# Joining the setup of a latent stage's first two batches, projecting half of the queries earlier, copying some keys later, and loading 4 MB of weights inside the last batch of the stage before

## The edit

- Batches of stage 1: `late_queries` moves from inside the cross-attention to before it, behind the transposes of the next batch's rows. In its old place in the attention stands `next_keys`, half of the next batch's keys (chunks 0 to 3) in PSUM bank `psO[:, 0]`, copied by VectorE; the other half (chunks 4 to 7) stays behind the attention, copied by ScalarE. In the last batch the queries stay late. VectorE's routing pieces, one of its copies in the self-attention and GpSimd's scatters are shifted to fit.
- Last batch of stage 1: the 4 MB of `wqL`, `wkvL` and `woL` are issued once VectorE has done its copy after `V2_JOB`, and no longer behind the batch.
- Entry of stage 3: the fetches of batch 2 are put between the pieces of batch 1's context rows and latents on GpSimd (`entry`); VectorE copies values before it adds rows of batch 0, and adds the rows of batch 1 between copies, earlier than before. `weights1(0)` and `weights1(1)` are issued after the context loads of stage 3.
- The double normalisation of the latents takes one inverse root of `var * (1 + eps) + eps * eps` instead of two inverse roots in a row.

```diff
@@ -26,6 +26,7 @@
 EPS = 1e-5
+EPS_TWICE, GAIN_TWICE = EPS * EPS / (1.0 + EPS), 64.0 * (1.0 + EPS)
@@ -282,11 +283,11 @@
-        def inverse_root_column(engine, note, chain, y, var, t, v):
+        def inverse_root_column(engine, note, chain, y, var, t, v, eps=EPS, gain=64.0):
             for i in range(1, 3):
-                note(engine.tensor_scalar(v[:, i:i + 1], var, EPS, 64.0 / 4 ** i, ALU.add, ALU.mult))
-            chain(engine.tensor_scalar(v[:, 0:1], var, EPS, 64.0, ALU.add, ALU.mult))
+                note(engine.tensor_scalar(v[:, i:i + 1], var, eps, gain / 4 ** i, ALU.add, ALU.mult))
+            chain(engine.tensor_scalar(v[:, 0:1], var, eps, gain, ALU.add, ALU.mult))
@@ -382,7 +383,7 @@
         ACT_JOBS, DVE_JOBS, R1_JOB, V2_JOB, R2_JOB = 16, 16, 4, 6, 10
-        SCATTER_JOBS = (0, 8, 9, 11, 12, 13, 14, 15)
+        SCATTER_JOBS = (0, 9, 10, 11, 12, 13, 14, 15)
@@ -476,6 +477,10 @@
             store_turned(B - 2)
+            sp.wait_ge(dve_evac, JOBS_BEFORE + DVE_JOBS * (B - 1) + V2_JOB + 1)
+            sp.dma_start(wqL, a["wqL"].rearrange("(c p) n -> p c n", p=P)).then_inc(wL_in, 16)
+            sp.dma_start(wkvL, a["wkvL"].rearrange("(c p) n -> p c n", p=P)).then_inc(wL_in, 16)
+            sp.dma_start(woL, a["woL"].rearrange("(c p) n -> p c n", p=P)).then_inc(wL_in, 16)
@@ -541,14 +546,7 @@
-            sp.dma_start(wqL, a["wqL"].rearrange("(c p) n -> p c n", p=P)).then_inc(wL_in, 16)
-            sp.dma_start(wkvL, a["wkvL"].rearrange("(c p) n -> p c n", p=P)).then_inc(wL_in, 16)
-            sp.dma_start(woL, a["woL"].rearrange("(c p) n -> p c n", p=P)).then_inc(wL_in, 16)
             experts0(L0E, S0)
-            sp.wait_ge(S0.y_full, L0E.NBLK + 1)
-            weights1(0)
-            weights1(1)
             def context_of(b):
@@ -568,6 +566,9 @@
                 store_rows1(b - 3)
+            sp.wait_ge(S0.y_full, L0E.NBLK + 1)
+            weights1(0)
+            weights1(1)
@@ -640,11 +641,13 @@
-            def context_rows(b, done=None):
+            def context_rows(b, done=None, between=None):
...
                 for c in range(NS):
+                    if between:
+                        between(c)
@@ -690,13 +693,13 @@
                     scatter_tile(b - 1)
-                    scatters_behind(b, 1, 2)
+                    scatters_behind(b, 1, 1)
...
                 if not first and not last:
-                    scatters_behind(b, 3, 5)
+                    scatters_behind(b, 2, 6)
@@ -784,31 +787,37 @@
-            def fetch0(b, reuse):
+            def fetch_slots(b, reuse):
...
                 wait_apart(pool, S0.staged, B + b)
+            def fetch_piece(k):
+                nc.gpsimd.indirect_dma_start(
+                    out=yk[:, k, :], out_offset=None, in_=ydram[0],
+                    in_offset=bass.IndirectOffsetOnAxis(ap=st8[:, 0, k:k + 1], axis=0)).then_inc(S0.yk_in[0], 16)
+            def fetch0(b, reuse):
+                fetch_slots(b, reuse)
                 for k in range(L0E.K):
-                    nc.gpsimd.indirect_dma_start(
-                        out=yk[:, k, :], out_offset=None, in_=ydram[0],
-                        in_offset=bass.IndirectOffsetOnAxis(ap=st8[:, 0, k:k + 1], axis=0)).then_inc(S0.yk_in[0], 16)
-            def latents(b):
+                    fetch_piece(k)
+            def latents(b, between=None):
                 wait_apart(pool, lat_stats, b + 1)
-                var, r1, r2, left = cmv[0:T, 3, 1:2], ry[0:T, 3:4], ry[0:T, 1:2], ry[0:T, 0:1]
-                inverse_root_column(nc.gpsimd, note, chain, r1, var, rt[0:T, 0:1], ve[0:T, 0:3])
-                chain(nc.gpsimd.tensor_tensor(left, var, r1, ALU.mult))
-                chain(nc.gpsimd.tensor_tensor(left, left, r1, ALU.mult))
+                r = ry[0:T, 2:3]
...
                 nc.gpsimd.tensor_tensor(latn[:], xb, cmv[0:T, 3, 0:1].broadcast_to([T, D]), ALU.subtract)
-                inverse_root_column(nc.gpsimd, note, chain, r2, left, rt[0:T, 0:1], ve[0:T, 0:3])
-                chain(nc.gpsimd.tensor_tensor(ry[0:T, 2:3], r1, r2, ALU.mult))
-                nc.gpsimd.tensor_tensor(latn[:], latn[:], ry[0:T, 2:3].broadcast_to([T, D]), ALU.mult).then_inc(lat_ready, 1)
+                if between:
+                    between(NS)
+                inverse_root_column(nc.gpsimd, note, chain, r, cmv[0:T, 3, 1:2], rt[0:T, 0:1], ve[0:T, 0:3], EPS_TWICE,
+                                    GAIN_TWICE)
+                nc.gpsimd.tensor_tensor(latn[:], latn[:], r.broadcast_to([T, D]), ALU.mult).then_inc(lat_ready, 1)
             def normalise1(r, reuse=True):
@@ -835,10 +844,22 @@
+            def fetch_some(i):
+                for k in range(2 * i, 2 * i + 2):
+                    fetch_piece(k)
+            def entry():
+                fetch0(1, True)
+                fetch_slots(2, True)
+                context_rows(1, between=fetch_some)
+                latents(1, fetch_some)
+                context_rows(2)
             def batchL(b, turned, routed):
-                if not isinstance(b, int) or b:
-                    latents(b)
+                latents(b)
@@ -846,10 +867,11 @@
-            for b in range(4):
-                batchL(b, max(0, b - 1), max(0, b - 2))
+            entry()
+            for b in range(2, 4):
+                batchL(b, b - 1, b - 2)
             with pool.Fori(4, B - 1) as b:
-                step.enter(b - 4, 49)
+                step.enter(b - 4, 36)
@@ -1163,12 +1185,14 @@
                 project_T(wq2, hT2, 512, 4, psO[:, 1, :]).then_inc(dve_full, 1)
-                return {PAIRS // 2: (dve_evac, dve.now())}, {}
-            def ranked_queries(r):
-                tile_ranks(r)
-                return late_queries()
+                return {PAIRS // 2: (dve_evac, dve.now())}
+            def next_keys():
+                pe.wait_ge(act_evac, act.now())
+                dve.next()
+                project_T(wk1, hT1, 0, 4, psO[:, 0, :]).then_inc(dve_full, 1)
+                return {0: (dve_evac, dve.now())}
             def batch(b, begin, last):
@@ -1191,15 +1215,30 @@
                     transpose_h(hn1)
-                pe.wait_ge(act_evac, q2_done)
-                banks = held(1, 1) if not last else held(0, 1)
+                if last:
+                    pe.wait_ge(act_evac, q2_done)
+                    banks = held(0, 1)
+                    second = None
+                else:
+                    a, d = act.now(), dve.now()
+                    banks = {act.turn: (act_evac, a), 2 + dve.turn: (dve_evac, d)}
+                    second = late_queries()
+                    pe.wait_ge(act_evac, a - 1)
+                    pe.wait_ge(dve_evac, d - 1)
...
                     banks["T"] = (S0.ranks_read, b)
-                attention(FIRST, qT2, kT2, v2, S, SC, spreadA, banks, None if last else lambda side: half_qk(wq1, "q1", side),
-                          late_queries if begin else lambda: ranked_queries(b - 1))
+                def late():
+                    if not begin:
+                        tile_ranks(b - 1)
+                    if last:
+                        return late_queries(), {}
+                    return second, next_keys()
+                attention(FIRST, qT2, kT2, v2, S, SC, spreadA, banks, None if last else lambda side: half_qk(wq1, "q1", side), late)
                 if not last:
-                    for side in range(2):
-                        half_qk(wk1, "k1", side)
+                    project_T(wk1, hT1, 512, 4, bank_for_act()).then_inc(act_full, 1)
@@ -1764,7 +1803,7 @@
                     copy4(qT1[:, 0:4, :], QSCALE)
-                    copy4(kT1[:, 0:4, :])
+                    copy4(kT1[:, 4:8, :])
@@ -2115,7 +2154,7 @@
-            def attention(order, keys, size, spread, between=None, late=None):
+            def attention(order, keys, size, spread, between=None, late=None, behind=None):
@@ -2140,6 +2179,8 @@
                 invert_half(spread, 1, unit.now())
+                if behind:
+                    behind()
...
             def late_queries():
@@ -2147,6 +2188,12 @@
                                         ALU.mult).then_inc(dve_evac, 1)
+            def next_keys():
+                dve.wait_ge(dve_full, jobs.next())
+                nc.vector.tensor_copy(kT1[:, 0:4, :], psO[:, 0, 0:4 * T].rearrange("p (j t) -> p j t",
+                                                                                 j=4)).then_inc(dve_evac, 1)
             def copy4(dst, scale=None):
@@ -2242,16 +2289,19 @@
-            def routed_queries(r):
-                places(r)
-                slots(r, 0)
-                slots(r, 1)
+            def queries_and_keys(r, last):
+                if r is not None:
+                    places(r)
                 late_queries()
+                if r is not None:
+                    slots(r, 0)
+                if not last:
+                    next_keys()
             def route_piece(r, k, behind):
```

(34 more changed lines are left out.)

## The program it belongs to

```python
# layer 0: adaLN, self-attention, adaLN, cross-attention to the context, adaLN, GLU; 16 heads of 64
h1 = adaln(x, t, norm1_w, norm1_b)
x = mha(h1, h1, attn1_wq, attn1_wk, attn1_wv, attn1_wo, attn1_bo) + x
h2 = adaln(x, t, norm2_w, norm2_b)
x = mha(h2, context, attn2_wq, attn2_wk, attn2_wv, attn2_wo, attn2_bo) + x
h3 = adaln(x, t, norm3_w, norm3_b)
x = glu_ff(h3, ff_w1, ff_b1, ff_w2, ff_b2) + x
# layer 0, second half, on the normalised x: 64 experts, 8 chosen for every token, and a shared one
top_scores, top_idx = jax.lax.top_k(sigmoid(hidden_states @ router_w), 8)
routed = einsum('bsei,eih->bsh', silu(gate_out) * up_out * router_mask[..., None], expert_down_k)
x = x + shared + routed
# layer 1: the normalised x are the latents; they attend to the context and to themselves
x_ = layer_norm(context, ln1_w, ln1_b)
lat = layer_norm(latents, ln2_w, ln2_b) * (1.0 + scale[:, None, :]) + shift[:, None, :]
kv = concatenate((x_, lat), axis=-2) @ Wkv.T
out = attention(lat @ Wq.T, kv) @ Wo.T
# layer 1, second half: 8 experts, one chosen for every token
```

## Where the time went without the edit

| what | value |
|---|---|
| median of 3 runs | 2773.25 us (2772.94 to 2776.93) |
| time of the profiled execution | 2777.12 us |
| its span | 2775.0 us, 61020 instructions |
| TensorE matmul busy | 2649.2 us (95%) |
| TensorE weight load busy | 1838.3 us (66%) |
| VectorE busy | 1515.7 us (55%) |
| ScalarE busy | 1101.0 us (40%) |
| GpSimd busy | 903.2 us (33%) |
| mean DMA rate | 52 GB/s |

### Profiler output for the unedited kernel

One profiled execution on the slowest core, in us unless ns is written; L12 is line 12 of the kernel. 1 busy time (PEld: TensorE's weight loads), 2 busy tenths in 40 slices (PEclk: granted clock), 3 DMA queues, 4 the chain that ended last, 5 costly groups with the idle time before them and its releaser, 6 DMA issues. The chain is left out here.

```text
span 2775.0 us, 61020 instructions
## 1 busy us (share of the span) xinstructions
PE 2649.2 (95%) x18023; PEld 1838.3 (66%) x18024; DVE 1515.7 (55%) x4435; ACT 1101.0 (40%) x2902; POOL 903.2 (33%) x1743
## 2 busy tenths in 40 slices
PE   8999999999999999998899988999999999999698
PEld 5777776777777767775566645665666665656597
DVE  4555555555555555555666645655556655554332
ACT  2443444334434443343366623443334433334222
POOL 2121112222211222221455526444444344440343
PEclk9999999999999999999899999999999999999799
DMA  7000000000000000002588841000010000100351
GB/s 243 4 9 7 9 9 9 9 9 3 7 7 9 9 9 9 9 4 99 173 255 254 198 127 38 26 22 22 22 39 27 22 22 22 30 18 5 99 179 26
DMA packets 87780, 145.65 MB, mean 52 GB/s; under 512 B 22418, under 2 KB 64399, under 8 KB 86176
## 3 DMA queue, kind: packets, MB, share of 16 engines
q1 hardware_dynamic: 44320, 84.85, 9.6%
q0 software_dynamic: 20848, 41.09, 5.7%
q10 hardware_dynamic: 22544, 18.89, 2.0%
HBM read 116.17 MB, written 29.51 MB: 53 GB/s over the span
## 5 line engine op out<-in xcount | busy, mean ns | idle before, releaser
L1037 PE MATMUL psG<-W,ctxT 128*125 128x512 f32 (+2 forms) x896 | 406.8, 597 | 4.8 <-DVE v L2754 4.8
L1031 PE MATMUL psG<-ctxT,W 128*128 128x375 f32 (+1 forms) x1024 | 385.6, 524 | 2.8 <-ACT ctxT L1910 1.5
L1031 PEld LDWEIGHTS psG<-ctxT,W 128*128 128x128 f32 x1024 | 189.3, 190 | 161.3 <-issue 106.7
L1678 ACT ACTIVATE probs<-psG,nmax 112x375 f32<-112x375 f32 (+1 forms) x384 | 233.1, 618 | 147.2 <-DVE nmax L2126 147.2
L1037 PEld LDWEIGHTS psG<-W,ctxT 128*125 128x125 f32 (+2 forms) x896 | 160.8, 187 | 180.6 <-issue 170.2
L1025 PEld LDWEIGHTS psG<-hT,W 128*128 128x128 f32 x2304 | 267.3, 194 | 17.1 <-ACT hT L1709 14.8
L1025 PE MATMUL psG<-hT,W 128*128 128x112 f32 x2304 | 272.2, 278 | 1.9 <-ACT hT L1709 1.9
L2126 DVE TENSOR_REDUCE nmax<-psG 112x1 f32<-112x375 f32 (+1 forms) x384 | 208.6, 599 | 64.3 <-PE psG L966 60.2
L664 POOL DMA_INDIRECT slot_table<-stt,st x120 | 114.1, 951 | 340.7 <-DVE qT L2155 124.3
L991 PEld LDWEIGHTS psO<-probsT,v 125*64 125x64 f32 (+2 forms) x3584 | 173.3, 137 | 65.2 <-issue 61.1
L991 PE MATMUL psO<-probsT,v 125*64 125x112 f32 (+2 forms) x3584 | 200.5, 263 | 0.0
(11 more groups left out here) (428 smaller groups left out, 4704.3 us busy)
## 6 DMA issues: line engine op xcount, KB each, us to landing
W<-in_ew SPq DMA_DIRECT2D x64, 384.0 KB, 4.3
expert_rows<-W ACTq DMA_DIRECT2D x144, 128.0 KB
W<-in_ew SPq DMA_DIRECT2D x8, 2048.0 KB, 8.3
ctxT<-in_ctxT SPq DMA_DIRECT2D x16, 375.0 KB, 3.1
kT<-in_ctx SPq DMA_DIRECT2D x16, 375.0 KB
normed_rows<-hrow SPq DMA_DIRECT2D x32, 112.0 KB, 1.9
W<-normed_rows,ids POOLq DMA_INDIRECT x144
slot_table<-stt,st POOLq DMA_INDIRECT x136, 2.1
```

The source lines that it names most:

```text
L1031: mm = nc.tensor.matmul(bank[:, 0:n], wt[:, c, n0 + j * P:n0 + (j + 1) * P], src[:, c, 0:n], start=(c == 0), stop=(c == DC - 1))
L1037: mm = nc.tensor.matmul(bank[0:kn, 0:512], src[:, c, k0:k0 + kn], wt[:, c, n0 + half * 512:n0 + (half + 1) * 512], start=(c == 0), stop=(c ...
L1678: nc.scalar.activation(probs[:, 2 * (u % 2) + i, 0:keys], pair_bank(order, scores_slot(u), i)[0:T, 0:keys], ACT.Exp, bias=nmax[:, h:h + 1] ...
```

## A guess before measuring

The prediction took TensorE to bound the kernel in stage 1 and the latent stage, so only its idle time could be won. It summed 17 + 12 + 1 = 30 us, to 2743 us, with 2733 to 2757 as the range.

## Timing with the edit

Run time went down by 1.4%.

| | before | after |
|---|---|---|
| median | 2773.66 us (2772.94 to 2776.93, 4 runs) | 2735.49 us (2732.84 to 2737.04, 4 runs) |
| ratio | | 0.9859, 95% interval 0.9842 to 0.9876 |
| span of the profiled execution | 2775.0 us | 2733.4 us |

The account below looks back on a forecast made before the run.

Parts of the forecast that it names:

- the term of 12 us: Entry of the latent stage: shorter VectorE chain, batch 1's adds moved and the full clock back sooner, together about 12 us.
- The wait in front of the cross-attention's scores: Stage 1: the projection moved in front fills TensorE's wait for ScalarE's transposed rows, 17.8 us in 15 waits; 16 to 17 us.
- nothing opens in the old place: Stage 1, inside the attention: a projection of keys of the same size takes the moved projection's place, so no gap.
- the step that only TensorE's idle time can be won: Stage 1 and latent stage: TensorE bounds the kernel and its matmuls stay the same, so only idle time can go.
- one inverse root in place of two: Latent stage entry: shortens VectorE's chain in front of the latents' transpose, which TensorE waits for, by about 3.4 us.
- the adds of batch 1: Latent stage entry: eight adds (4.59 us) ahead of the first maxima, TensorE waiting 6.97 us; between earlier copies they cost nothing.
- the clock: Latent stage entry: a shorter idle stretch brings TensorE's full clock back sooner, an estimated 2 us.
- The 4 MB of latent weights: Loads move to a stretch with DMA nearly idle; the expert stage waits for its slot table, not these weights; 1 us.
- The way to the other side: Stage 1: keys in the first outputs' PSUM bank stall TensorE 2.5 us in 15 batches, 37 us, giving 2780 us; slower 0.03.

## Looking back

### Why the prediction was right, and where its sum was off

The forecast was 2743 us, with 2733 to 2757 as the range. Measured were 2735.49 us: 38.2 us won, where the sum had 30. The direction and the range held. The main cause is in stage 1, which is 26.1 us shorter in the traces: about 18 us from a wait of TensorE that is now filled with work, and about 9 us from one reordered copy of VectorE. The entry of the latent stage is 12.5 us shorter. Of the sum's terms one was right in size and cause, one cause of 9 us was missing, and the term of 12 us came out at its size partly by luck.

**The wait in front of the cross-attention's scores (16 to 17 us forecast): right.** TensorE waited 1.2 us in 15 batches for ScalarE's turned rows, and the queries' projection of 2 us, moved in front, covers it. The move of queries and keys alone made the kernel 19.4 us faster (2754.28 against 2773.71 us), 17.7 of them in the trace of stage 1. The forecast said that nothing opens in the old place because keys of the same size fill it. That is needed: with the keys put behind the attention again the kernel took 2753.13 us, 17.6 more than the changed one.

**VectorE's copy in the self-attention: missing.** The change moves one copy of 0.62 us behind two normalisations, and the sum had nothing for it. Alone it made the kernel 9.0 us faster (2764.67 us), which is about the size of what the measured time has beyond the forecast. The wait list shows only 3.0 us for this place, 0.2 us at a time. The rest is in transposes that start later than they could and in a group of eight that took 1.14 us instead of 0.96. The forecast began with the step that only TensorE's idle time can be won. That step failed here: of the 8.7 us that this copy gives in stage 1, 5.8 were counted as TensorE's busy time.

**The entry of the latent stage (12 us forecast, 12.5 found): the size was right, partly by luck.** The forecast had 3.4 us for one inverse root in place of two, 6.97 for the adds of batch 1, and 2 for the clock. The root is worth that: with the two roots back on VectorE the kernel was 3.35 us slower, and TensorE's wait went from 3.97 to 7.3 us. The adds are worth less: put back, they cost 3.6 us by the median and 3.2 in the trace of the entry. TensorE's wait grew by only 4.7 us, because 2.3 of the 6.97 us stay for VectorE's copy and statistics, and part of the 4.7 came back behind it. The 2 us for the clock are not shown as a gain. TensorE's busy time up to the first latents did fall, from 23.1 to 21.5 us, but that stretch ends with VectorE's latents and not with TensorE's work: with the whole of this part changed and only the loads left early, the stretch got 3.0 us shorter, no more than the root gives.

What made up for it is the largest single cause at the entry, which the forecast left out, though the diff shows it: the loads of the first two experts (4 MB) no longer start together with the last stores of expert rows. GpSimd's first fetch waits for these stores. It began 10.3 us behind their issue in the kernel before and 2.5 us in the changed one. Put back, these loads cost 5.3 us (2740.78 us), and moved alone they gave 6.7 us (2766.86 us); the rest of the entry, changed alone, gave 4.5 us (2769.07 us). Merging the fetches of batch 2 into the latents of batch 1 gave about 1 us back, through a lower clock behind a wait of 1.2 us for GpSimd.

**The 4 MB of latent weights (1 us forecast): not contradicted.** With their load put back behind stage 1 the kernel took 2737.74 us, 2.25 us more, which the intervals do not separate. In the mean over 14 traces stage 2 is 1.4 us shorter with the early load, less than its scatter of 4 us. A cost of 5 us or more is seen in no trace.

**The way to the other side did not happen.** The forecast feared that keys in the PSUM bank of the first outputs would stall TensorE by 2.5 us per batch. In the batch looked at VectorE empties that bank at 305.65 to 306.27 us of the trace, the outputs start at 308.12, and TensorE's list of waits has none for it.

The parts add up. Against the kernel before, the copy, the move of queries and keys, the moved expert loads and the rest of the entry gave 9.0, 19.4, 6.7 and 4.5 us when made alone, 39.6 us together, where the whole change gives 38.2.

### What to carry to other kernels

Read the wait list together with the durations: where TensorE waits only 0.2 us but the group behind takes longer than the same group elsewhere, the wait is inside the group, and in a loop over batches it is worth a look at what the releasing engine does just before. A large load that nothing needs for a long time should not be issued beside a small store that a chain waits for. A filler in a wait is worth the hole that it covers and not its own length, so measure the hole with the place empty. A difference of 2 us between two traces says little in a stage that scatters by 4 us over kernels that do not touch it: compare it with every trace at hand.

### What the runs showed of the hardware that was not expected

Two stores of 128 KB that shared the DMA engines with 4 MB of loads from another queue released their waiter 10.3 us behind their issue in the kernel before, and 2.5 us behind it in the changed kernel, without the loads. Beside the loads the stores' queue moved 50 packets in 2 us, one for one with the loads' 49, although the loads' packets were 16 times as large; without them it moved 177 packets in 1 us.

A wait of about 1 us can cost as much again by the clock, and need not. In the changed kernel TensorE stood idle for 2.3 us between 1650 and 1660 us (10 less 3.45 and 4.28), 1.2 of them waiting for GpSimd, and its granted clock was 0.66 in the second 5 us, which means the lower level, 1.2 GHz, for a part of them. Six kernels with this wait show the same 0.66. With the fetches out of GpSimd's way it stood idle for 1.5 us there (10 less 3.48 and 5.00), and the clock stayed at 1.00, the full 2.4 GHz. But in the kernel with the keys behind the attention it stood idle for 2.8 us at the same place (10 less 2.97 and 4.24), and the clock stayed at 1.00 all the same. So the idle time of such a stretch does not decide by itself; what does stays open. The Trainium skill, TensorE: Matmul & The Clock Gate, in its part on the clock gate, says that the engine falls to 1.2 GHz after idling and comes back with activity; the trace agrees in kind, with 0.57 and 0.66 behind idle stretches, and the idle 2.8 us at 1.00 show that not every such stretch lowers it.
